# Another order of the ramp on all engines of a two-layer pre-norm GNN kernel: Wv's load goes behind the second norm's turn, and the first k and q products take the high parts of the weights first

**Profile.** The page is one execution under the profiler, slowest core; times in us unless marked ns, Lnnn a source line. Parts: engine busy times, 40 slices in busy tenths (PEclk is TensorE's granted clock), DMA queues, the critical chain, the costliest instruction groups (busy, mean ns, idle before and its releaser), DMA issues.

```text
span 2028.4 us, 54468 instructions
## 1 busy us (share of the span) xinstructions
PE 2000.2 (99%) x17508; PEld 1281.8 (63%) x17508; DVE 1760.8 (87%) x4152; ACT 1595.0 (79%) x4491; POOL 1402.9 (69%) x1416
## 2 busy tenths in 40 slices
PE   7999999999999999999999999999999999999997
PEld 6666666666666666666666666666666666666653
DVE  8988888888888888888888888888888888888886
ACT  5778877877787787778778787877888787787885
POOL 3767776776777677677767767776776777677683
PEclk9999999999999999999999999999999999999999
DMA  6555555555555555555555545555555555555553
GB/s 199 132 125 129 132 122 131 123 134 125 126 130 123 130 122 136 123 128 129 125 129 123 135 122 130 126 128 127 124 134 124 130 125 128 127 124 129 118 105 84
DMA packets 611642, 258.30 MB, mean 127 GB/s; under 512 B 545040, under 2 KB 561424, under 8 KB 610960
## 3 DMA queue, kind: packets, MB, share of 16 engines
q1 hardware_dynamic: 611600, 257.78, 53.8%
HBM read 89.92 MB, written 33.55 MB: 61 GB/s over the span
## 4 chain that ended last, share of the span: by engine, by line
PE 97%; DVE 1%; DMA 1%; issue 0%; ACT 0%; POOLq 0%; POOL 0%; SPq 0%; ACTq 0%; DVEq 0%
PE ps_qk_b L739 6%; PE ps_qk_a L739 6%; PE ps_qk_a L742 6%; PE ps_qk_a L740 6%; PE ps_whh L739 5%; PE ps_qk_b L740 5%; PE ps_qk_b L742 5%; PE ps_v_edge L739 5%; PE ps_v_edge L742 5%; PE ps_v_edge L740 5%; PE ps_whh L740 5%; PE ps_whh L742 5%; PE ps_o L740 5%; PE ps_o L739 5%; PE ps_o L742 5%; PE ps_scores L781 5%
## 5 line engine op out<-in xcount | busy, mean ns | idle before, releaser
L1046 ACT ACTIVATE probs<-probs,neg_max 128x128 f32<-128x128 f32 x1024 | 396.2, 406 | 3.2 <-DVE neg_max L1408 3.2
L594 POOL TENSOR_TENSOR w_raw<-probs,w_raw 128x512 f16<-128x512 f32 x128 | 170.9, 1335 | 201.8 <-ACT w_raw L1073 201.8
L594 POOL TENSOR_TENSOR p_parts<-probs,p_parts 128x512 f16<-128x512 f32 x128 | 170.4, 1331 | 201.4 <-ACT p_parts L1073 201.3
L550 POOL TENSOR_TENSOR qk_lo<-qk,qk_hi 128x512 f16<-128x512 f32 x256 | 297.5, 1163 | 11.7 <-DVE qk_hi L1358 11.7
L579 POOL TENSOR_TENSOR probs<-probs,row_inv_scaled 128x512 f32<-128x512 f32 x256 | 262.5, 1047 | 5.9 <-DVE row_inv_scaled L1466 5.8
L1504 DVE SCALAR_TENSOR_TENSOR x<-ps_o,undo,x_res 128x512 f32<-128x512 f32 x128 | 96.1, 751 | 146.5 <-PE ps_o L742 145.5
L1046 ACT ACTIVATION_READ_ACCUMULATOR probs<-probs,neg_max 128x1 f32 x1024 | 211.4, 206 | 0.0
L1348 DVE TENSOR_TENSOR h_parts<-h,h_parts 128x512 f16<-128x512 f32 x256 | 209.9, 820 | 1.1 <-ACT h_parts L1102 1.0
L1004 ACT ACTIVATE edge_relu<-ps_v_edge,wh 128x128 f32<-128x128 f32 x128 | 47.0, 367 | 193.8 <-PE ps_v_edge L860 191.3
L739 PE MATMUL ps_whh<-w1T_lo,h2T 128*128 128x512 f16 x512 | 194.7, 380 | 2.8 <-DVE wh_lo L1350 1.4
L739 PE MATMUL ps_o<-woT_lo,ctxT_hi 128*128 128x512 f16 x512 | 194.1, 379 | 0.8 <-DVE ctxT_lo L1350 0.8
(11 more groups left out here) (149 smaller groups left out, 6387.5 us busy)
## 6 DMA issues: line engine op xcount, KB each, us to landing
x_norm<-in_x SPq DMA_DIRECT2D x128, 256.0 KB, 2.9
x_res<-in_x SPq DMA_DIRECT2D x128, 256.0 KB, 2.9
out<-y SPq DMA_DIRECT2D x128, 256.0 KB, 2.1
adj_sb<-in_adj SPq DMA_DIRECT2D x128, 128.0 KB, 2.1
h1T<-h_parts SPq DMA_TRANSPOSE x128, 3.2
h2T<-h_parts SPq DMA_TRANSPOSE x128, 3.4
w_raw<-in_WkT SPq DMA_DIRECT2D x1, 1024.0 KB, 5.0
w_raw<-in_WqT SPq DMA_DIRECT2D x1, 1024.0 KB, 7.1
```

The lines of the kernel that those rows point to most:

```text
L550: nc.gpsimd.tensor_tensor(qk_lo[at], qk[:, f0:f0 + 2], qk_hi[at], ALU.subtract).then_inc(done, 1)
L594: nc.gpsimd.tensor_tensor(p_parts_of(u)[:, 1, heads], probs[:, u % 2, heads], p_parts_of(u)[:, 0, heads], ALU.subtract).then_inc(p_lo_made, 1)
L1046: ins = nc.scalar.activation(probs[:, u % 2, h], probs[:, u % 2, h], ACT.Exp, bias=neg_max[:, u % 2, h:h + 1], accum_out=row_sum[:, u % 2, ...
```

**Starting point.**

| what | before |
|---|---|
| time, median of 3 runs | 2030.08 us (2029.48 to 2031.93) |
| profiled execution, its own time / span | 2030.2 us / 2028.4 us |
| TensorE busy | 2000.2 us, 99% |
| VectorE / ScalarE / GpSimd busy | 1760.8 / 1595.0 / 1402.9 us |
| mean granted TensorE clock | 0.998 |
| TensorE in the chain that ended last | 97% |

**Task.**

```python
h = jnp.maximum(_layernorm(x, axis=-1), 0.0)
q, k, v = (proj(Wq, bq), proj(Wk, bk), proj(Wv, bv))
scores = jnp.einsum('bhqd,bhkd->bhqk', q, k) * SCALE
scores = scores * (adj + adj)[:, None, :, :]
attn = jax.nn.softmax(scores, axis=-1)
ctx = jnp.einsum('bhqk,bhkd->bhqd', attn, v)
x = x + jnp.einsum('bse,fe->bsf', ctx, Wo) + bo

h = jnp.maximum(_layernorm(x, axis=-1), 0.0)
Wh = jnp.einsum('bsi,io->bso', h, W)
e = Wh @ a[:OUT_F, :] + jnp.swapaxes(Wh @ a[OUT_F:, :], 1, 2)
e = jax.nn.leaky_relu(e, negative_slope=ALPHA)
attention = jax.nn.softmax(jnp.where(adj > 0.5, e, NEG_INF), axis=1)
x = x + jax.nn.elu(jnp.einsum('bst,bto->bso', attention, Wh))
```

**Change tried.** The lists of all five engines in the ramp are put in another order, and in `project_qk` the products for t < 0 (k and q of the first pair) are issued high part of the weights first: sixteen products with the high parts, then a wait for the low parts, then eight with the low parts. The number of products is the same. Slots and drain are not touched; neither are `pair_turned`, which is called ahead of each of these products, and the first lines of TensorE's ramp, up to the first k product.

```diff
# sync engine (DMA issue)
                 load_x_norm(0)
+                load_bias_columns()
                 load_w(0)
-                load_bias_columns()
-                load_x_res(0)
+                load_adj(0)
                 load_x_norm(1)
+                load_bo()
+                load_x_norm(2)
                 load_w(1)
                 h1_split(0)
                 turn_h1(0)
-                load_x_norm(2)
-                load_w(2)
-                load_adj(0)
                 load_x_norm(3)
-                load_x_res(1)
                 h1_split(1)
                 turn_h1(1)
+                load_w(2)
                 load_adj(1)
...
# TensorE, project_qk
-                    for f in range(f0, f0 + 2):
-                        mm = split_product(dst[:, (f - f0) * 2 * S:(f - f0 + 1) * 2 * S],
-                                           lambda c: wT_hi[w][:, c, f * P:(f + 1) * P],
-                                           lambda c: wT_lo[w][:, c, f * P:(f + 1) * P],
-                                           lambda c: h1T[:, buf, 0, c, :],
-                                           lambda c: h1T[:, buf, 1, c, :], C)
+                    if t < 0:
+
+
+                        for f in range(f0, f0 + 2):
+                            cols, at = slice(f * P, (f + 1) * P), dst[:, (f - f0) * 2 * S:(f - f0 + 1) * 2 * S]
+                            for c in range(C):
+                                for part in (1, 0):
+                                    pe.matmul(at, wT_hi[w][:, c, cols], h1T[:, buf, part, c, :],
+                                              start=(f == f0 and c == 0 and part == 1), stop=False)
+                        pe.wait_ge(w_lo_part, W_PARTS * (1, 2)[t + 2])
+                        for f in range(f0, f0 + 2):
+                            cols, at = slice(f * P, (f + 1) * P), dst[:, (f - f0) * 2 * S:(f - f0 + 1) * 2 * S]
+                            for c in range(C):
+                                mm = pe.matmul(at, wT_lo[w][:, c, cols], h1T[:, buf, 0, c, :], start=False,
+                                               stop=(f == f0 + 1 and c == C - 1))
+                    else:
...
# ScalarE, ramp
                 high_parts(0, 0)
                 high_parts(0, 1)
+                norm_1(2)
                 high_parts(1, 0)
-                norm_1(2)
                 norm_1_high(2)
+                evacuate_qk(-2, 2, qk_b_psum, qk_b_lo_made, qk_b_made)
                 high_parts(1, 1)
-                evacuate_qk(-2, 2, qk_b_psum, qk_b_lo_made, qk_b_made)
+                norm_1(3)
                 evacuate_qk(-2, 0, qk_a_psum, qk_a_lo_made, qk_a_made)
-                norm_1(3)
...
# VectorE, ramp
                 magnitude(0)
+                norm_1_stats(1)
                 h1_low(0)
-                norm_1_stats(1)
                 norm_1_stats_done(1)
                 variance(1, 0, aggr1, var1)
                 scale_of(0)
                 shifted(1, 0, rstd1, shift1, h1_made)
-                magnitude(1)
-                h1_low(1)
+                norm_1_stats(2)
                 undo_factors(0)
-                norm_1_stats(2)
-                low_parts(0, 0)
                 norm_1_stats_done(2)
                 variance(2, 0, aggr1, var1)
+                h1_low(1)
+                magnitude(1)
+                shifted(2, 0, rstd1, shift1, h1_made)
+                low_parts(0, 0)
+                norm_1_stats(3)
+                scale_of(1)
                 low_parts(0, 1)
-                scale_of(1)
-                norm_1_stats(3)
-                shifted(2, 0, rstd1, shift1, h1_made)
-                barred_pairs(0)
                 norm_1_stats_done(3)
                 variance(3, 0, aggr1, var1)
                 undo_factors(1)
+                shifted(3, 0, rstd1, shift1, h1_made)
+                low_parts(1, 0)
+                h1_low(2)
+                magnitude(2)
+                low_parts(1, 1)
...
```

More of the change, by code:

```diff
@@ L425, in ramp @@
                 load_x_norm(4)
-                load_x_res(2)
-                load_adj(2)
                 load_w(3)
@@ L432, in ramp @@
                 turn_h1(2)
+                load_x_res(0)
                 x_norm_used(2)
@@ L436, in ramp @@
                 turn_h1(3)
-                load_w(4)
-                load_bo()
+                load_x_res(1)
+                load_adj(2)
+                load_adj(3)
+                load_x_res(2)
+                x_norm_used(3)
+                load_x_norm(7)
+                load_x_res(3)
+                x_norm_used(4)
+                load_x_norm(8)
                 h1_split(4)
@@ L441, in ramp @@
                 turn_h1(4)
-                load_adj(3)
+                load_w(4)
                 h1_split(5)
@@ L445, in ramp @@
                 turn_h1(5)
[L446 to L451, removed]
+                x_norm_used(5)
+                load_x_norm(9)
+                adj_used(0)
+                load_adj(4)
                 probs_split(0)
                 turn_probs(0)
+                load_a()
                 probs_split(1)
@@ L458, in ramp @@
                 turn_h1(6)
[L459 to L462, removed]
             def slot(t):
@@ L616, in ramp @@
                 rstd_1(3)
+                qk_low_a(-2)
                 qk_low_b(-2)
                 rstd_1(4)
-                qk_low_a(-2)
+                qk_low_a(-1)
+                qk_low_b(-1)
                 rstd_1(5)
-                qk_low_b(-1)
-                qk_low_a(-1)
+                qk_low_a(0)
+                qk_low_b(0)
+                probs_over_sum(0, 0)
                 rstd_1(6)
[L624 to L627, removed]
                 probs_over_sum(0, 1)
                 probs_low(0, 0)
-                qk_low_a(1)
                 probs_low(0, 1)
                 qk_low_b(1)
+                qk_low_a(1)
                 probs_over_sum(1, 0)
+                x_and_bias(0)
+                rstd_1(7)
                 probs_over_sum(1, 1)
@@ L636, in ramp @@
                 probs_low(1, 1)
-                rstd_1(7)
-                x_and_bias(1)
[L639 to L643, removed]
+                qk_low_a(2)
+                rstd_2(0)
+                probs_over_sum(2, 0)
+                qk_low_b(2)
+                probs_over_sum(2, 1)
+                x_and_bias(1)
             def slot(t):
@@ L758, in project_qk @@
                     w, buf = "kq"[t % 2], (t // 2 + 1) % 2
-                    for f in range(f0, f0 + 2):
-                        mm = split_product(dst[:, (f - f0) * 2 * S:(f - f0 + 1) * 2 * S],
-                                           lambda c: wT_hi[w][:, c, f * P:(f + 1) * P],
-                                           lambda c: wT_lo[w][:, c, f * P:(f + 1) * P],
-                                           lambda c: h1T[:, buf, 0, c, :],
-                                           lambda c: h1T[:, buf, 1, c, :], C)
+                    if t < 0:
[12 more added lines that the diff above has]
+                    else:
+                        for f in range(f0, f0 + 2):
+                            mm = split_product(dst[:, (f - f0) * 2 * S:(f - f0 + 1) * 2 * S],
+                                               lambda c: wT_hi[w][:, c, f * P:(f + 1) * P],
+                                               lambda c: wT_lo[w][:, c, f * P:(f + 1) * P],
+                                               lambda c: h1T[:, buf, 0, c, :],
+                                               lambda c: h1T[:, buf, 1, c, :], C)
                     mm.then_inc(psum, 1)
@@ L882, in ramp @@
                 project_qk(-1, 2, qk_b_psum, qk_b_made)
+                turn_largest(2)
                 project_qk(-1, 0, qk_a_psum, qk_a_made)
-                turn_largest(2)
                 wo_bv()
@@ L887, in ramp @@
                 project_qk(0, 0, qk_a_psum, qk_a_made)
+                turn_largest(3)
                 project_qk(0, 2, qk_b_psum, qk_b_made)
                 scores(0)
-                turn_largest(3)
                 values(0, edges_of=-1)
+                scores(1)
                 pair_turned(1)
+                project_qk(1, 2, qk_b_psum, qk_b_made)
+                values(1, edges_of=-1)
                 project_qk(1, 0, qk_a_psum, qk_a_made)
[L894 to L897, removed]
                 values(2, edges_of=-1)
@@ L900, in ramp @@
                 project_qk(2, 0, qk_a_psum, qk_a_made)
+                turn_largest(4)
+                project_qk(2, 2, qk_b_psum, qk_b_made)
+                context(0, h_of=-1)
                 scores(2)
                 values(3, edges_of=-1)
-                context(0, h_of=-1)
-                project_qk(2, 2, qk_b_psum, qk_b_made)
                 o_product(0)
@@ L1110, in ramp @@
                 high_parts(0, 1)
+                norm_1(2)
                 high_parts(1, 0)
-                norm_1(2)
                 norm_1_high(2)
+                evacuate_qk(-2, 2, qk_b_psum, qk_b_lo_made, qk_b_made)
```

(96 more changed lines are left out.)

**Effect.** New time over old: 1.004, so close to no change.

The changed kernel takes 2038.88 us (median of 5 runs, 2035.53 to 2039.14) against 2029.98 us for the kernel before: a ratio of 1.004, 95% interval 1.0029 to 1.005. It is slower, by 8.9 us at the medians; forecast was 2034.4.

What follows compares the result with a forecast made beforehand. TensorE, gapless from 150 to 1900 us, was taken to bound the kernel, so only the ramp counted: first q product 3.9 us later plus 0.4 for small waits gave 2034.4 us, range 2031.8 to 2037.5.

Steps and rivals of the forecast that it cites:

- The second turn, freed from Wv's load: Ramp, ahead of the first k product: the turn no longer shares DMA engines with Wv's 1 MB, saving at most 1.8 us.
- The magnitude of Wq would come some 3 us later: VectorE's ramp: Wq's magnitude stands behind four more items, some 3 us, plus up to 0.5 for Wk's load; ends near 17.3.
- the 4.63 us of warming products: TensorE's ramp: they start only once Wq's magnitude ends near 17.3 and take 4.63 us; first k product near 22.
- The wait in `pair_turned` for the low parts: Ahead of the first products: it still waits for both low parts, ending near 21.8, so high parts first gives nothing.
- q is held by VectorE's chain: VectorE's chain runs to about 29.5, k products end near 27.3: a new 2 us gap, first q product about 29.8.
- 0.4 us for small waits behind it: Ramp behind the first q product: small waits add 0.4 us to the loss.
- 3.9 us up to q: Ramp: the first q product moves from 25.92 to about 29.8, a loss of 3.9 us.

**Why the prediction was wrong in size and right in direction.**

The forecast was 2034.4 us, slower by 4.4, for the reason that VectorE's new list holds the first products of TensorE longer than the freed DMA engines release them. The measured loss is 8.9 us. **Main cause: in the new ramp VectorE reaches Wq's magnitude 3.9 us later (15.56 us instead of 11.63; 2.6 by its own new order, 1.3 by the loads'), so TensorE idles 3.4 us, its granted clock drops to 0.50, and its first q product comes at 31.76 us instead of 25.92.** With the head of VectorE's list put back alone, TensorE idled 0.6 us there, the clock stayed at 1.00, the first k product came at 21.11 us instead of 25.31, and the kernel took 2034.97 us, 3.9 less than the new one. TensorE has no gap from 150 us to 1900 us in either kernel, so nothing gives such a loss back.

The 3.9 us are not all the list's. Of the 4.1 us between the profiled executions 1.6 are gained in the ramp (a new wait of 1.99 us ahead of q brings a low-clock stretch of its own) and 0.8 in a wait in the drain; the other 1.7 are a stretch of 3.4 us at the low clock in the drain, which that execution of the new kernel has and this one has not. The kernel before has it too (there the same products take 5.92 us, without it 4.23), so the 8.9 us between the profiled executions of before and new compare like with like.

The 8.9 us are: 5.8 up to the first q product (4.8 up to the first k product, 1.0 of gap between), 2.1 in two waits for low parts of v at 58.8 and 75.3 us, 0.8 in the drain's longest wait for a turn (1.1 instead of 0.3), and 0.2 not placed. The 4.8 are the turn of Wq's magnitude, 3.9 later, and the warming products, 2.7 longer, less the 1.8 of the wait that is gone. Point by point:

- *The second turn, freed from Wv's load, would save at most its 1.8 us of wait.* Right: the turn was issued at 15.71 and landed within 4.4 us instead of 5.9, and the wait is gone. That the gain would be lost was right too.
- *The magnitude of Wq would come some 3 us later plus up to 0.5 for the loads, ending near 17.3.* It ended at 17.8. The sum was close and its parts were not. The loads cost more than allowed: Wk, issued 0.5 us later, landed 1.4 us later. In the new kernel with the head of the load order put back alone, Wq's magnitude started at 14.27, so 1.3 us are the loads' and 2.6 VectorE's. The new load order alone, in the old kernel, cost 3.6 us (2033.58): the forecast had missed that Wq's load too lands late, behind two loads more.
- *Then the 4.63 us of warming products start, first k product near 22.* This is the step that failed. The duration was carried over from a clock of 1.00, while the forecast's own sum has TensorE idle for about 4 us in front of them: from 13.4 us (the warming products ahead of the turn ended at 12.9 before, plus the 0.5 for the load) to 17.3. The products took 7.31 us, the first k product came at 25.31. With that idle time filled by 28 more products alone, they took 4.63 us again, the clock stayed at 1.00, and the first k product came at 23.20 although the loads landed 0.5 us later. The kernel took 2035.85 us, 3.0 less; up to the first q product 2.1 of them are gained. The rest fits the clock in the drain (seven of its nine executions had a mean granted clock of 0.999, four of the new kernel's five 0.997), but is not shown.
- *The wait in `pair_turned` for the low parts makes high parts first worthless.* Right: with that wait turned into one for the high parts, the 1.05 us gap ahead of q was gone, and k's start was untouched.
- *q is held by VectorE's chain, with Wv's magnitude ahead of the last low part, to 29.8.* The chain was read right, the holder not. In the new kernel VectorE had finished Wv's magnitude at 27.65 and idled 2.57 us for the last high part of Wq, which ScalarE's list puts behind the evacuation of the first k product. So q hung on the k product and with it on the half clock, and came at 31.76. With the idle time filled it came at 29.65, so the whole miss at q, 2.0 us, is the clock's.
- *0.4 us for small waits behind it.* This is the second step that failed, and the larger in size: the term had no row behind it and measured 3.1 (2.1, 0.8 and 0.2). The two waits for low parts of v (0.56 and 1.53 us) are of the same size in every kernel tried that has the new order of the first three units, wherever its first q product stood between 28.5 and 31.8 us; with the new load order alone one of 0.28 us is left. They belong to that later part of the ramp. It was not put back by itself, so which item makes them is open. The second stands behind a low part of W1 that took 2.21 us on VectorE, against about 1.28 for the other such parts; a GpSimd instruction had begun just ahead of it (see the section on the hardware). The 0.8 us in the drain are there in all five kernels that keep VectorE's new head, one item of it moved back or not, and in none of the three with the old one (1.1 to 1.2 us against 0.3); how the ramp reaches so far is not shown.

The range ended at 2037.5, 1.4 us too low. The forecast had 3.9 us up to q and 0.4 behind it; measured were 5.8 and 3.1. Either miss, 2.0 or 2.7 us, is larger than those 1.4.

The Trainium skill's page "TensorE: Matmul & The Clock Gate", Part 1, says that the array's default state is the throttled one and that activity releases it. The trace of the ramp agrees: 0.50 sets in within the idle stretch, and 1.00 returns at 23.8 us while warming products run.

**What to carry to other kernels.**

Before a duration of TensorE is carried over into a new order, ask what TensorE does just ahead of it: a gap of 3.4 us here made 4.6 us of products into 7.3. A term for "small waits" wants rows too: 0.4 us here were 3.1. Before a difference of 1 or 2 us between times is put down to a change, compare the start times of the same instruction in both traces, since a stretch at the low clock elsewhere (1.7 us in the drain here) can make as much. Where several engines' lists feed one gapless engine, follow each item to the wait that ends last on every list in turn; moving one item alone (Wq's magnitude here) only moved the wait and brought 0.4 us at q. A wait moved inside a function is worth nothing while the caller still waits for the same thing ahead of it.

**What the runs showed of the hardware.**

- The same length of idle time does not settle here whether the clock falls. In the ramp it stayed at 1.00 after idle times of 0.4 to 1.8 us (1.80 in the kernel before, ahead of its first k product) in all kernels of the study. After 1.99 us (VectorE's head put back, ahead of q) it fell during the products behind the gap, to 0.50:

```profile
26.00:28.00 2.00, 0.51 (x5) 0.21 (x3) 1.42 (x3) 0.93 (x1) 0.00 (x0) 1.00 0.30 109
28.00:30.00 2.00, 1.50 (x12) 1.29 (x13) 2.00 (x3) 1.05 (x2) 0.00 (x0) 0.90 0.00 0
30.00:32.00 2.00, 2.00 (x12) 1.39 (x10) 1.98 (x3) 1.18 (x3) 0.54 (x1) 0.50 0.99 148
32.00:34.00 2.00, 2.00 (x16) 1.63 (x15) 0.83 (x5) 0.00 (x0) 0.99 (x1) 0.75 0.90 290
```

  After 2.61 us (Wq's magnitude alone moved) it fell behind the gap too, and after 3.4 us within the gap. The low clock outlasts the cause: TensorE was busy throughout 30 to 32 us.
- In the drain, waits of 1.17 and 1.39 us stand within 4 us in every kernel. In five of the eight profiled executions the granted clock was 0.50 for 3.4 us from around the end of the second one (from 2005.1 us in the kernel before), in three it stayed at 1.00. So it can fall around shorter idle times too, and the same sequence of products and waits does not always end the same way.
- Not every execution of one kernel pays for the clock alike. One of the new kernel's five took 2035.53 us at a mean granted clock of 0.999, the others 2038.65 to 2039.14 at 0.997. Its ramp stretch, 6.8 us at half clock, alone takes 0.17% off the mean, so that execution cannot have had it whole; why it had not is open.
- Instructions of VectorE and GpSimd can hold each other up. In all six kernels with the new order of the first three units a GpSimd instruction began 0.02 to 0.03 us ahead of the low part of W1, which took 2.21 to 2.22 us:

```profile
72.42 1.16 POOL L594 TENSOR_TENSOR w_raw<-probs,w_raw 128x512 f16<-128x512 f32 x1 [0.29 <-ACT w_raw L1089]
72.44 2.21 DVE L1348 SCALAR_TENSOR_TENSOR w1T_lo<-w_raw,scale,w1T_hi 128x1024 f16<-128x1024 f32 x1
```

  With the old order the low part began first, by 0.06 us: it took 1.28 us and the GpSimd instruction 2.23 instead of 1.16. That the one that starts second waits for the other fits both; it was not tested by itself, and not every pair shows it (a low part took 1.28 us with GpSimd's `rstd`, 1.52 us, running beside it).
- A 1 MB load's time to landing depends on what is queued with it: Wq's took 7.1 us before and 9.1 in the new kernel, with the loads of adj, bo and a third unit issued ahead of it; with the head of the load order put back, and these loads behind it, it took 7.0. The Trainium skill's page "DMA: Bandwidth & Descriptors", section "Queues, rings and completion order", says that on each DMA engine descriptors are consumed in ring order; this agrees.
